# Storing the first 128 rows of y in strips of 8 KB, 8 KB and 24 KB rows

## The diff under test

The first 128 rows of the first half are stored in three pieces, strip 0, strip 1 and strips 2 to 4, each as soon as ScalarE has written it. The other three images are stored as before. A piece of 8 KB rows has 128 rows of 2048 values.

```diff
-PIECES = [[[(0, STRIPS)], [(0, STRIPS)]], [[(0, 2), (2, STRIPS)], [(0, STRIPS)]]]
+PIECES = [[[(0, 1), (1, 2), (2, STRIPS)], [(0, STRIPS)]], [[(0, 2), (2, STRIPS)], [(0, STRIPS)]]]
```

## The computation

```python
h = jax.nn.sigmoid(x @ w + b)        # x: 512 x 10202, w: 10202 x 32
y_pred = jax.nn.sigmoid(h @ w.T)     # y: 512 x 10202
```

## Where the time went without the edit

| what | us |
|---|---|
| median of 3 runs (lowest to highest) | 108.25 (107.82 to 108.45) |
| profiled execution, own time | 108.54 |
| profiled execution, span | 106.8 |
| TensorE matmul busy | 60.6 |
| ScalarE busy | 39.3 |
| one sigmoid of 128x1024, start to start | 0.92 |
| TensorE on the second half's x (line 136) | 56.9 to 65.8 |

### One profiled run, no edit

How to read it: one execution, slowest core, us unless ns; L and a number is a source line. 1 busy time by engine, 2 the same in 40 slices (tenths; PEclk the granted TensorE clock), 3 DMA queues, 4 the chain that set the end, 5 groups by cost and what they waited for, 6 DMA issues and landing times.

```text
span 106.8 us, 1163 instructions
## 1 busy us (share of the span) xinstructions
PE 60.6 (57%) x504; PEld 27.1 (25%) x504; DVE 3.9 (4%) x5; ACT 39.3 (37%) x44; POOL 2.1 (2%) x11
## 2 busy tenths in 40 slices
PE   0069001991009959999999997799999700000000
PEld 0069000450004524333334654333333100000000
DVE  0007400000000010000000001000000000000000
ACT  4000000000000016999999200499999960000000
POOL 5200000000000000000000000000000000000000
PEclk9999975599755999999999999999999965555555
DMA  3999979997999699988978999899979999999940
GB/s 69 391 522 491 430 307 491 491 491 298 430 491 491 292 445 491 491 368 368 482 321 367 459 428 474 367 459 443 443 334 427 486 427 445 419 443 459 459 183 15
DMA packets 1442, 43.21 MB, mean 405 GB/s; under 512 B 160, under 2 KB 160, under 8 KB 160
## 3 DMA queue, kind: packets, MB, share of 16 engines
q1 hardware_dynamic: 1440, 43.18, 95.3%
HBM read 22.28 MB, written 20.89 MB: 404 GB/s over the span
## 4 chain that ended last, share of the span: by engine, by line
PE 31%; DMA 28%; ACT 18%; ACTq 1%; DVE 1%; SPq 1%; issue 1%
DMA x_sb<-x 28%; ACT x_sb L183 16%; PE logits_ps L153 16%; PE logits_ps L136 14%; PE logits_ps L143 1%; ACT y_sb L183 1%; ACT h_sb L178 1%; ACTq L34 1%; DVE partial_sb L168 1%; SPq L89 0%; SPq L83 0%; ACTq L177 0%
## 5 line engine op out<-in xcount | busy, mean ns | idle before, releaser
L153 PE MATMUL logits_ps<-wT_sb,h_sb 32*128 32x512 f32 x160 | 33.9, 634 | 1.5 <-ACT h_sb L178 1.2
L136 PE MATMUL logits_ps<-x_sb,wb_sb 128*32 128x256 f32 x320 | 20.9, 425 | 15.2 <-DMA x_sb<-x 15.2
L183 ACT ACTIVATE y_sb<-logits_ps 128x1024 f32<-128x1024 f32 x20 | 18.4, 1124 | 1.2 <-PE logits_ps L153 1.2
L183 ACT ACTIVATE x_sb<-logits_ps 128x1024 f32<-128x1024 f32 x20 | 18.4, 1124 | 1.2 <-PE logits_ps L153 1.2
L153 PEld LDWEIGHTS logits_ps<-wT_sb,h_sb 32*128 32x128 f32 x160 | 11.5, 183 | 23.1 <-ACT x_sb L183 10.3
L136 PEld LDWEIGHTS logits_ps<-x_sb,wb_sb 128*32 128x32 f32 x320 | 10.8, 122 | 25.4 <-DMA x_sb<-x 16.1
L178 ACT ACTIVATE h_sb<-logits_ps,wb_sb 128x256 f32<-128x256 f32 x2 | 0.9, 474 | 43.3 <-PE logits_ps L143 43.3
L124 PE MATMUL logits_ps<-ident,wb_sb 128*128 128x128 f32 x20 | 4.5, 422 | 6.3 <-DMA wb_sb<-wb 6.3
L124 PEld LDWEIGHTS logits_ps<-ident,wb_sb 128*128 128x128 f32 x20 | 4.1, 227 | 6.3 <-issue 6.3
L163 DVE COPY wT_sb<-logits_ps 128x1024 f32<-128x1024 f32 (+1 forms) x3 | 3.0, 1043 | 8.8 <-PE logits_ps L124 8.8
L168 DVE COPY partial_sb<-logits_ps 128x256 f32<-128x256 f32 x2 | 0.9, 426 | 53.6 <-PE logits_ps L136 53.6
(11 more groups left out here) (1 smaller groups left out, 0.1 us busy)
## 6 DMA issues: line engine op xcount, KB each, us to landing
x_sb<-x SPq DMA_DIRECT2D x4, 5120.0 KB, 19.7
y<-y_sb SPq DMA_DIRECT2D x2, 5101.0 KB, 21.1
y<-x_sb SPq DMA_DIRECT2D x1, 5101.0 KB, 19.2
y<-x_sb SPq DMA_DIRECT2D x1, 3053.0 KB, 16.2
y<-x_sb SPq DMA_DIRECT2D x1, 2048.0 KB, 14.4
wb_sb<-wb SPq DMA_DIRECT2D x1, 1280.5 KB, 5.4
```

What stands on the lines that cost most here:

```text
L136: step = nc.tensor.matmul(partial_ps[g * D:(g + 1) * D, :], wb_sb[:, t * D:(t + 1) * D], x_sb[:, t * HB:(t + 1) * HB], start=t < GROUPS, s ...
L153: step = nc.tensor.matmul(logits_ps[:, n % PAIR_BUFFERS, i, :], h_sb[rows, b * P:(b + 1) * P], wT_sb[rows, j * BANK:(j + 1) * BANK], start ...
L183: nc.scalar.activation(y_home[half][:, b, m * PAIR * BANK:(m + 1) * PAIR * BANK], logits_ps[:, n % PAIR_BUFFERS, :, :], ACT.Sigmoid).then_ ...
```

## Forecast, written ahead of the run

The prediction took the DMA queue, not the engines, to bound the kernel: gain 0, cost 0 to 0.2 us, so 108.25 + 0.1 = 108.35 us. It predicted 108.3 us, range 107.5 to 108.9.

## Measured

Run time stayed within half a per cent, up by 0.36%.

| | kernel before | changed kernel |
|---|---|---|
| median of 22 runs, us | 108.19 (107.41 to 108.96) | 108.58 (107.92 to 108.90) |
| ratio, 95% interval | | 1.0036 (1.0018 to 1.0053) |
| profiled execution, own time / span, us | 108.54 / 106.8 | 108.60 / 106.8 |

The kernel became slower by 0.36%, about 0.4 us (0.2 to 0.6). The two profiled executions lie only 0.06 us apart, less than that, so their spans cannot show the loss; but they show in what order the transfers land. These are the page's lines on the DMA of the changed kernel: the share and rate in 40 slices, the count of packets, and the stores of `y` with their sizes and the time from issue to landing.

What follows compares the result with a forecast made beforehand.

Steps and rivals of the forecast that it cites:

- the small remainder: Whole kernel: gain 0 and cost 0 to 0.2 us, taken as 0.1 us slower; chance of the same time 0.63, slower 0.17.
- the sum: Whole kernel: 108.25 us before plus 0.1 us for added issues and row pieces, with gain 0, giving 108.35 us.
- the path that ends last: DMA queue part landing last: load at 57.9 us, first image 12.1 us behind it, then three images without a gap.
- The hole of DMA share around 54 us: Between 53.5 and 54.0 us: share 0.33 read as some engines run dry, filled by earlier issue off the last-ending path.
- The 82 GB/s: Kernel's end, 103 to 104 us: low rate read as most engines done early, so engines that ran dry only finish earlier.
- strongest way to a faster kernel: Around 54 us: if the engine landing last was dry, closing a 0.7 us hole gives 107.5 us; chance of faster 0.2.
- the argument of the last landing: First image: its store lands 12.1 us behind the load's landing at 57.9 us, so earlier issue gains 0.
- The cost of the pieces: First image's store: two more issues and 256 more row pieces cost 0 to 0.2 us, at 0.1 us per 128 pieces.
- The delay of the load: Last load of x: if early pieces took its bandwidth, data would reach TensorE up to 6 us late, absorbed by slack.
- 7.1 us of slack: Last store: issued at 87.2 us with its turn at 94.3, so 7.1 us could absorb a late load.

## Afterwards

### Why the prediction was right, and where its steps were not

**The time.** Forecast were 108.3 us and, as the likeliest case, no change that matters; the range was 107.5 to 108.9. Measured was 108.58 us beside 108.19, ratio 1.0036 (1.0018 to 1.0053). The sign of the small remainder was forecast too, since the sum had no gain and only a cost. Its size was not: the sum took 0.1 us, and the measured difference is 0.4, of which the runs explain about half.

**No gain, because nothing on the path that ends last was moved.** This step held. The queue is full from the first load to the last store, so an early piece can only wait. This is the main cause of the outcome. In the changed kernel the pieces issued at 43.0 and 44.8 us landed only at 60.2 and 62.7, behind the last load at 57.6, and the first image was complete at 70.0 us, exactly as before. The last store landed at 106.4 us in both traces. An earlier place in a full queue is not an earlier landing.

**The hole of DMA share around 54 us.** The prediction read a share of 0.33 between 53.5 and 54.0 us as engines that had run dry, and said that earlier stores would fill it. That step failed. With stores waiting in the queue since 43 us the share in the same stretch is 0.00, and the average from 52.5 to 55.5 us is 0.95. Laid out by start and length, the packets and one fetch of instructions fill the engines in both kernels. The packets around the switch from loading to storing take up to 3.3 us, and a view with slices shorter than they are shows peaks and holes that are not idleness. The 82 GB/s that the prediction read between 103 and 104 us as most engines being done are the same illusion: 10 of the 16 were still working at 103 us, 5 at 104 and one at 105. The gain of 0.7 us that the prediction kept as its strongest way to a faster kernel could not be had. It did no harm to the sum, because the sum did not count the filling as gain; the right answer rests on the argument of the last landing, not on this reading.

**The cost of the pieces.** This is the only loss that the runs bear out, and the sum put it too low. The prediction read 0.1 us for one more store off the image that was already split, so 0.2 for two, and then took 0.1, the middle of 0 to 0.2. Its reading was right: in the kernel before the split image takes 12.19 us and the two behind the first that are whole 12.10. With the first image in 20 pieces, all issued late, the kernel took 110.06 us in place of 108.20, about 0.1 us for each of 19 more stores, and the image itself took 14.0 us in place of 12.1. With all images in five strips it took 109.59 us, again 0.1 us a store. Two more stores are then 0.2 us, the upper end of what was allowed. By the packet lengths most of it is the rows, 8 to 9 ns for each of 8 on an engine, and 9 ns the completion. With the change's three pieces, all issued only once the whole image was ready, the kernel took 108.46 us, 0.24 us over before (0 to 0.5), which agrees.

**What is left.** The change cost 0.4 us (0.2 to 0.6), and the pieces account for 0.2, the lower edge of that interval. The rest may be chance or a cost of issuing stores while x is still loading. With one store more and its first piece early the kernel was 0.4 us slower (0.15 to 0.65), where pieces say 0.1; with no store more and the same early piece it took 108.30 us, and with that piece late 108.13, against 108.08 before, a difference that the intervals do not separate from zero. In the traces the load lands between 57.3 and 57.9 us with early stores and without, and the first image in two pieces then takes 12.26 us either way, so they show no such cost on the path that ends last. This half stays open.

**The delay of the load.** The prediction asked whether early stores might take bandwidth from the second half's x and found 7.1 us of slack for it. The slack was not needed: the load landed at 57.6 us, against 57.8 before. Nor could it have been 6 us: the two early pieces take the queue 2.5 us each.

The Trainium skill gives in "DMA: Bandwidth & Descriptors", section "Anatomy of one DMA — SWDGE (gpsimd) path", a fixed time of about 2 us for a DMA that GpSimd issues, most of it the wait for the write's receipt. These stores are issued by SyncE, for which that section gives no figure. The runs here show that in their full queue no such time adds up: 19 more stores cost 1.8 us in all, where 2 us each would be 38.

### What to carry to other kernels

Before splitting a store so that it starts earlier, look at the landing of the transfer ahead of it: if the queue is full until then, the early piece waits, and each further store adds its cost (here 0.1 us for 128 rows). A split is worth it only where the queue would otherwise be empty, and the emptiness should be read from landings, or from slices of the trace longer than its longest packets. For a cost near the noise, multiply it: 19 stores gave a clear cause in four runs, where two had left it open in 22.

### What the runs showed of the hardware

The switch from loads to stores is visible in every trace. The view by half microseconds gives the kernel before 341 GB/s on average from 52 to 56 us (328, 688, 246, 82, 245, 408, 326, 408) and the changed one 291, but it books a packet whole where it starts. Laid out by start and length they move 325 and 327 GB/s there, against 431 and 429 from 60 to 64 us, which is 1 us of the queue lost. No order or time of issue removed the long packets. Why packets take longer there was not tried.

A second observation is only read, not tested. Four loads of x of equal size should land about 12.1 us apart, eight packets of 1.51 us on each engine, and one step does: 31.95 to 44.06 us. But the second load lands 13.7 us after the first, and the fourth 13.8 us after the third. In the windows that lead up to these two, from 24 to 28 and from 50 to 58 us, the DMA section of the kernel before has one packet of another queue, which is the fetch of instructions (packets, MB, share of the 16 engines' time):

```profile
q8 instruction: 1, 0.02, 1.5%
...
q8 instruction: 1, 0.02, 1.0%
```

1.5% of 16 engines over 4 us is one engine for 1.0 us. The trace does not name a packet's engine, but on an engine each packet starts where the last one ended, so the packets of the kernel before can be joined into 16 chains, all of them with eight packets for each load. The first fetch, at 25.47 us, takes 0.98 us in the chain that ends last, at 105.89 us, and the load packet behind it takes 2.02 us in place of 1.51. That makes this engine 1.5 us late for the second load. The second fetch is in another chain, which ends second last, at 104.92. The fourth load is late because of the first chain again: one of its packets at the switch takes 3.31 us, where the slow ones of the other engines take 1.8 to 2.7. The other 14 engines end between 102.8 and 104.7 us. So what the kernel's end waits for here is the engine that lost 1.5 us to a fetch and 1.8 us at the switch; that the fetch caused the slow packet beside it is not tested.
